# Causal attention on one core: value products of four heads in one run, the maxima's pieces spread by width, loads per head, an unrolled group loop, and the mask inside VectorE's row maximum

## What was changed

- The value products of a step's four heads are issued together; before, pieces could stand between the two pairs. The last step's products of a group follow the first scores of the next group, and likewise the turning of its sums.
- The pieces are spread over steps 2 to 35 in proportion to the queries of a step, by width, rather than five to a step.
- On VectorE, the pieces that hold the diagonal (64 of 160) are masked inside the row maximum: one instruction adds a table of 0 and -1e30 and takes the maximum. TensorE's mask product for them goes.
- A diagonal step's scores are one product of full remaining width and the mask, rather than up to three products.
- The first group's maxima are taken over whole rows, up to 2048 keys in one instruction, in all eight banks.
- q and k are loaded head by head, 48 transfers a group, as soon as the head before in that place is no longer needed.
- The group loop is written out, and the maxima after the last group are gone.

```diff
+    STEP_PAIRS = 2 * len(STEPS)
     PIECES = [(h, j, n) for h in range(HG) for j in range(TB) for n in range(0, (j + 1) * P, GT)]
-    FIRST_STEP, PER_STEP = 4, 5
-    FOUND = {n: PIECES[(n - FIRST_STEP) * PER_STEP:(n - FIRST_STEP + 1) * PER_STEP] if n >= FIRST_STEP else [] for n in range(len(STEPS))}
...
+    FIRST_STEP, LAST_STEP = 2, 35
...
+    def queries(n):
+        c, kt = STEPS[n]
+        return GT - max(kt - GP * c, 0) * P
+    def piece_width(u):
+        h, j, n = PIECES[u]
+        return min(GT, (j + 1) * P - n)
+    def spread():
+        room = sum(queries(n) for n in range(FIRST_STEP, LAST_STEP + 1))
+        cost = [piece_width(u) + P for u in range(len(PIECES))]
+        found, u, due = {n: [] for n in range(len(STEPS))}, 0, 0.0
+        for n in range(FIRST_STEP, LAST_STEP + 1):
+            due += queries(n) / room * sum(cost)
+            while u < len(PIECES) and (sum(cost[:u]) + cost[u] / 2 < due or n == LAST_STEP):
+                found[n].append(u)
+                u += 1
+        return found
+    FOUND = spread()
+    FIRST_OF_HEAD = {h: min(n for n in FOUND if any(PIECES[u][0] == h for u in FOUND[n])) for h in range(HG)}
+    FETCH_AHEAD = 4
...
+    def maxima_before(m):
+        return UNITS + (m - 1) * len(PIECES)
...
+        later_keys, masked_scores = ph.sb("later_keys", [P, GT]), ph.sb("masked_scores", [P, 2, GT])
...
+                def load(it, h):
+                    s, b, first = it % 2, it // (GROUPS // B), (it % (GROUPS // B) * HG + h) * HD
+                    for w, dst in enumerate((qT[s], kT[s])):
+                        for n, term in enumerate(TERMS):
+                            src = scratch[w, b:b + 1, term[w], first:first + HD, :].rearrange("o d t -> d o t")
+                            sp.dma_start(dst[n * HD:(n + 1) * HD, h:h + 1, :], src).then_inc(qk_in[s][h], 16)
...
+                for h in range(HG):
+                    load(0, h)
                 for k in range(2):
                     sp.dma_start(mask_in[:, k, :], ins["c_causal"][k]).then_inc(loaded, 16)
...
-                with sp.Fori(0, GROUPS // 2) as i:
-                    for s in range(2):
-                        it = i * 2 + s
-                        move_rows(1 - s, it + 1)
-                        sp.wait_ge(pv_done, (it + 1) * len(STEPS) + 1)
-                        load(s, (it + 2) % GROUPS)
-                sp.wait_ge(top_in, (GROUPS + 1) * (PARTS * 16) + 16)
+                sp.dma_start(later_keys[:, :], ins["c_later_keys"]).then_inc(loaded, 16)
+                load(1, 0)
+                move_rows(0)
+                for it in range(GROUPS):
+                    if it + 1 < GROUPS:
+                        for h in range(1, HG):
+                            sp.wait_ge(s_done, it * STEP_PAIRS + 2 * (FIRST_OF_HEAD[h] - FETCH_AHEAD))
+                            load(it + 1, h)
+                        move_rows(it + 1)
+                    if it + 2 < GROUPS:
+                        sp.wait_ge(s_done, (it + 1) * STEP_PAIRS)
+                        load(it + 2, 0)
...
+                def below_diagonal(place, s, h, j, n):
+                    width = min(GT, (j + 1) * P - n)
+                    q = qT[s][0:ROWS, h, j * P:(j + 1) * P]
+                    diagonal = n + width == (j + 1) * P
+                    last = nc.tensor.matmul(place[:, 0:width], q, kT[s][0:ROWS, h, n:n + width], start=True, stop=not diagonal)
+                    if diagonal:
+                        last = nc.tensor.matmul(place[:, width - P:width], ident[:, :], mask[:, 0, :], start=False, stop=True)
+                    return last
+                def unit(u):
+                    h, j = u // TB, u % TB
+                    if j == 0:
+                        pe.wait_ge(qk_in[0][h], LOADS * 16)
+                    if u >= 2:
+                        pe.wait_ge(max_done, u - 1)
+                    for n in range(0, (j + 1) * P, GT):
+                        last = below_diagonal(ps[:, 4 * (u % 2) + n // GT, :], 0, h, j, n)
+                    last.then_inc(score_done, 1)
...
+                def piece(m, u):
 
                     h, j, n = PIECES[u]
-                    place = ps[:, TOP_BANK + u % 2, :]
-                    q = qT[s][0:ROWS, h, j * P:(j + 1) * P]
-                    if u >= 2 or not isinstance(m, int):
-                        pe.wait_ge(max_done, m * len(PIECES) + u - 1)
-                    width = min(GT, j * P - n)
-                    if width > 0:
-                        last = nc.tensor.matmul(place[:, 0:width], q, kT[s][0:ROWS, h, n:n + width], start=True, stop=True)
-                    if width < GT:
-                        dst = place[:, j * P - n:(j + 1) * P - n]
-                        nc.tensor.matmul(dst, q, kT[s][0:ROWS, h, j * P:(j + 1) * P], start=True, stop=False)
-                        last = nc.tensor.matmul(dst, ident[:, :], mask[:, 0, :], start=False, stop=True)
-                    last.then_inc(score_done, 1)
+                    if j == 0:
+                        pe.wait_ge(qk_in[m % 2][h], (m // 2 + 1) * (LOADS * 16))
+                    pe.wait_ge(max_done, maxima_before(m) + u - 1)
+                    nc.tensor.matmul(ps[:, TOP_BANK + u % 2, 0:piece_width(u)], qT[m % 2][0:ROWS, h, j * P:(j + 1) * P],
+                                     kT[m % 2][0:ROWS, h, n:n + piece_width(u)], start=True, stop=True).then_inc(score_done, 1)
...
-                def scores(it, s, n, pair):
+                def scores(it, n, pair):
 
                     c, kt = STEPS[n]
-                    off = max(kt - GP * c, 0) * P
-                    pe.wait_ge(exp_done, it * PAIRS + 2 * n + pair + 1)
-                    for hh in range(2):
-                        h = 2 * pair + hh
-                        dst = ps[:, 2 * pair + hh, :]
+                    off, s = max(kt - GP * c, 0) * P, it % 2
+                    if it or n:
+                        pe.wait_ge(exp_done, it * STEP_PAIRS + 2 * n + pair - 1)
+                    for h in (2 * pair, 2 * pair + 1):
+                        dst = ps[:, h, :]
                         k = kT[s][:, h, kt * P:(kt + 1) * P]
-                        q = qT[s][:, h, c * GT:(c + 1) * GT]
+                        q = qT[s][:, h, c * GT + off:(c + 1) * GT]
+                        last = nc.tensor.matmul(dst[:, off:], k, q, start=True, stop=kt < GP * c)
                         if kt >= GP * c:
-                            nc.tensor.matmul(dst[:, off:off + P], k, q[:, off:off + P], start=True, stop=False)
                             last = nc.tensor.matmul(dst[:, off:off + P], ident[:, :], mask[:, 1, :], start=False, stop=True)
-                            if off + P < GT:
-                                last = nc.tensor.matmul(dst[:, off + P:], k, q[:, off + P:], start=True, stop=True)
-                        else:
-                            last = nc.tensor.matmul(dst[:, :], k, q, start=True, stop=True)
                     last.then_inc(s_done, 1)
...
-                def values(it, s, n, pair):
+                def values(it, n):
 
                     c, kt = STEPS[n]
-                    off = max(kt - GP * c, 0) * P
-                    pe.wait_ge(exp_done, it * PAIRS + 2 * n + pair + 3)
-                    if kt == 0 and pair == 0:
-                        pe.wait_ge(divided, it * CHUNKS + c + 1)
-                    for h in (2 * pair, 2 * pair + 1):
-                        last = nc.tensor.matmul(ps[h * VW:(h + 1) * VW, SUM_BANK + c % 2, off:], vs[s][:, kt, h, :], pT[(2 * n + pair) % 4][:, h % 2, off:],
+                    off, chunk = max(kt - GP * c, 0) * P, it * CHUNKS + c
+                    pe.wait_ge(exp_done, it * STEP_PAIRS + 2 * n + 2)
+                    if n == 0:
+                        pe.wait_ge(v_in, it + 1)
+                    if kt == 0 and chunk >= 2:
+                        pe.wait_ge(divided, chunk - 1)
+                    for h in range(HG):
+                        last = nc.tensor.matmul(ps[h * VW:(h + 1) * VW, SUM_BANK + c % 2, off:], vs[it % 2][:, kt, h, :], pT[(2 * n + h // 2) % 4][:, h % 2, off:],
                                                 start=(kt == 0), stop=(kt == GP * (c + 1) - 1))
-                    if pair:
-                        last.then_inc(pv_done, 1)
...
+                for u in range(UNITS):
+                    unit(u)
                 top_transposed(0)
...
-                with pe.Fori(0, GROUPS // 2) as i:
-                    for s in range(2):
-                        it = i * 2 + s
-                        pe.wait_ge(top_in, (it + 1) * (PARTS * 16) + 16)
-                        pe.wait_ge(v_in, it + 1)
-                        for n, (c, kt) in enumerate(STEPS):
-                            if n == FIRST_STEP:
-                                pe.wait_ge(qk_in[1 - s], (i + 1 + s) * (LOADS * 16))
-                            first = PER_STEP * (n - FIRST_STEP)
-                            pieces = range(first, first + len(FOUND[n]))
```

(206 more changed lines are left out.)

11 lines of the change are left out of this document (1 added, 10 removed).

## What the kernel has to compute

```python
def _L1_attn_b_ref(x, Wq, Wk, Wv, Wo):
    import jax, jax.numpy as jnp
    import numpy as np
    D_MODEL = 256
    NUM_HEADS = 16
    HEAD_DIM = D_MODEL // NUM_HEADS
    THETA = 10000.0
    B, S = (2, 512)

    def _apply_rope(t, cos, sin):
        te = t[..., 0::2]
        to = t[..., 1::2]
        re = te * cos - to * sin
        ro = te * sin + to * cos
        out = jnp.stack([re, ro], axis=-1)
        return out.reshape(t.shape)
    Bv, Sv, _ = x.shape

    def proj(W):
        return jnp.einsum('bsd,ed->bse', x, W).reshape(Bv, Sv, NUM_HEADS, HEAD_DIM).transpose(0, 2, 1, 3)
    q, k, v = (proj(Wq), proj(Wk), proj(Wv))
    pos = jnp.arange(Sv, dtype=jnp.float32)
    inv_freq = THETA ** (-jnp.arange(0, HEAD_DIM, 2, dtype=jnp.float32) / HEAD_DIM)
    ang = pos[:, None] * inv_freq[None, :]
    cos, sin = (jnp.cos(ang), jnp.sin(ang))
    q = _apply_rope(q, cos, sin)
    k = _apply_rope(k, cos, sin)
    scale = 1.0 / jnp.sqrt(jnp.float32(HEAD_DIM))
    scores = jnp.einsum('bhqd,bhkd->bhqk', q.astype(jnp.float32), k.astype(jnp.float32)) * scale
    causal = jnp.tril(jnp.ones((Sv, Sv), dtype=bool))
    scores = jnp.where(causal[None, None], scores, -jnp.inf)
    attn = jax.nn.softmax(scores, axis=-1)
    out = jnp.einsum('bhqk,bhkd->bhqd', attn, v.astype(jnp.float32))
    out = out.transpose(0, 2, 1, 3).reshape(Bv, Sv, D_MODEL)
    return jnp.einsum('bsd,ed->bse', out, Wo)
...
x = x + _L1_attn_b_ref(_layernorm(x, axis=-1), L1_attn_b_Wq, L1_attn_b_Wk, L1_attn_b_Wv, L1_attn_b_Wo)
```

## The kernel as it stood

| what | before |
|---|---|
| median of three runs | 14836.72 us |
| profiled execution | 14818.84 us |
| its span | 14816.9 us |
| first piece of the first group's maxima | 12913.5 us |
| value products, first and last start | 13032.8 and 14384.0 us |
| TensorE busy from 13600 to 13800 us | 177.48 of 200 us |
| VectorE busy from 13600 to 13800 us | 116.43 of 200 us |
| ScalarE busy from 13600 to 13800 us | 81.47 of 200 us |
| granted TensorE clock from 13600 to 13800 us | 0.95 |

### Profiler output for the unedited kernel

One profiled execution on the slowest core, in us unless ns is written; L12 is line 12 of the kernel. 1 busy time (PEld: TensorE's weight loads), 2 busy tenths in 40 slices (PEclk: granted clock), 3 DMA queues, 4 the chain that ended last, 5 costly groups with the idle time before them and its releaser, 6 DMA issues. The chain is left out here.

```text
span 14816.9 us, 232336 instructions
## 1 busy us (share of the span) xinstructions
PE 6600.0 (45%) x53605; PEld 4592.0 (31%) x53605; DVE 10244.3 (69%) x54621; ACT 8213.0 (55%) x42324; POOL 866.4 (6%) x824
## 2 busy tenths in 40 slices
PE   6222222222222222222222222246776567688887
PEld 5222222222222222222222222233444344333335
DVE  4777777777777777777777777763853983365551
ACT  4666666666666666666666666652642111133331
POOL 0000000000000000000000000000000861200000
PEclk8555555555555555555555555557996778789999
DMA  1000000000000000000100000000000000201110
GB/s 49 12 18 12 15 16 12 18 12 18 13 18 12 18 12 18 12 18 13 18 13 18 12 18 12 17 8 11 0 1 22 0 0 6 61 10 21 24 19 17
DMA packets 336648, 233.28 MB, mean 16 GB/s; under 512 B 23221, under 2 KB 319873, under 8 KB 335110
## 3 DMA queue, kind: packets, MB, share of 16 engines
q1 hardware_dynamic: 335366, 219.56, 7.9%
HBM read 193.64 MB, written 25.43 MB: 15 GB/s over the span
## 5 line engine op out<-in xcount | busy, mean ns | idle before, releaser
L515 PE MATMUL scan_p_car<-scan_hs,scan_mean_mat 32*32 32x2 f32 x16392 | 578.0, 198 | 6858.6 <-DVE scan_hb L642 6846.2
L515 PEld LDWEIGHTS scan_p_car<-scan_hs,scan_mean_mat 32*32 32x32 f32 x16392 | 402.1, 135 | 7037.5 <-DVE scan_hb L642 7025.0
L560 ACT ACTIVATE scan_act_ps<-scan_act_ps 128x64 f32<-128x64 f32 (+1 forms) x8193 | 1641.7, 200 | 64.6
L560 ACT ACTIVATE scan_act_ps<-scan_r 128x64 f32<-128x64 f32 x2048 | 466.2, 228 | 1869.9 <-DVE scan_r L639 1869.9
L542 PE MATMUL scan_p_y<-scan_c_masked,scan_hb 128*64 128x4 f32 x16384 | 1234.1, 253 | 0.0
L520 PE MATMUL scan_p_car<-scan_eps_row,ones 1*128 1x3 f32 x4102 | 1198.1, 360 | 38.7 <-DMA scan_a_log<-L_attn_a_A_log 38.5
L2378 DVE TENSOR_REDUCE attn_top_pieces<-attn_ps 128x1 f32<-128x512 f32 (+3 forms) x1440 | 824.0, 606 | 563.3 <-PE attn_ps L2261 325.4
L560 ACT ACTIVATE scan_cm<-scan_dl,scan_s 128x64 f32<-128x64 f32 x2049 | 712.1, 348 | 737.4 <-DVE scan_s L665 737.4
L542 PEld LDWEIGHTS scan_p_y<-scan_c_masked,scan_hb 128*64 128x64 f32 x16384 | 1055.4, 216 | 34.8
L639 DVE TENSOR_TENSOR scan_c<-scan_V,scan_cm 128x64 f32<-128x64 f32 x4096 | 739.8, 221 | 460.7 <-ACT scan_cm L560 413.5
L520 PEld LDWEIGHTS scan_p_car<-scan_eps_row,ones 1*128 1x128 f32 x4102 | 1020.2, 307 | 71.5 <-DMA scan_a_log<-L_attn_a_A_log 38.9
(11 more groups left out here) (451 smaller groups left out, 19876.9 us busy)
## 6 DMA issues: line engine op xcount, KB each, us to landing
scan_step_in<-scan_scratch SPq DMA_DIRECT2D x520, 256.0 KB, 6.1
attn_qT<-qk_scratch SPq DMA_DIRECT2D x60, 256.0 KB, 9.3
attn_kT<-qk_scratch SPq DMA_DIRECT2D x60, 256.0 KB, 18.7
qk_scratch<-qkv_parts SPq DMA_DIRECT2D x32, 384.0 KB, 2.5
scan_scratch<-prep_dts SPq DMA_DIRECT2D x32, 256.0 KB, 2.1
x<-L_attn_a_x SPq DMA_DIRECT2D x1, 4096.0 KB
out<-x SPq DMA_DIRECT2D x1, 4096.0 KB
filter_taps<-c_kT SPq DMA_DIRECT2D x1, 2048.0 KB
```

Of the source, the lines that this page charges most:

```text
L515: last = nc.tensor.matmul(p_car[slot][rows, 0:2], mean_mat[rows, :], hs[rows, :], start=False, stop=True)
L560: nc.scalar.activation(dst, src, func, **kw).then_inc(counts[par]["act"], 1)
```

## A guess before measuring

The prediction took VectorE as the changed kernel's bound: seven groups of 130 us (910) and a last of about 85 make 995 us against about 1358. With about 20 saved at the start, about 380 us together: 14450 us, between 14360 and 14540.

## Timing with the edit

Run time went down by 2.8%.

The changed kernel takes 14428.33 us, median of four runs (14423.11 to 14429.04), against 14840.23 us before (14822.92 to 14847.64): the ratio is 0.9723, with a 95% interval of 0.9706 to 0.974, or 412 us less. The forecast was 14450 us. The two profiled executions have spans of 14421.4 and 14816.9 us, 395.5 us apart.

What follows compares the result with a forecast made beforehand.

Steps and rivals of the forecast that it cites:

- TensorE sets the pace before, and two pairs of products cost twice what four together cost: Value products at 512 queries in the kernel before: two heads take 1.05 us, all four 1.06 us with nothing between.
- 28 us a group for joining: Joining the value products of four heads saves about 1 us each full step, about 28 us a group with narrower steps.
- The wait for loads goes, 82 us, and the 48 us at the groups' starts stay, as the maxima's rows are still moved late: Waits for the next heads' loads, 82 us in all, should go; the 48 us at groups' starts stay mostly.
- VectorE becomes the bound, 110 us nearly without gaps: In each changed group, VectorE's maxima (97 us), masked reductions (5), and sums, divisions and splits (8) make 110 us.
- the 130 us which the prediction gave a group: Length of each of seven changed groups: VectorE's 110 us, some 12 for steps without maxima, 8 of waiting; 910 us.
- The 20 us of gaps added to VectorE's time: Per changed group: some 12 us for the six steps without maxima and 8 us of waiting at the edge.
- The masked maximum costs little more: 64 maxima a group become a two-operand reduction; nearest row 691 ns at 512 against 680, so 5 us added.
- The feared 0.9 us: Strongest way to slower: the two-operand reduction costs 0.9 us more in each of 448 uses, giving 14855 us; slower 0.03.
- The last group 85 us, the start 20 us less: Last group without unneeded maxima: about 85 us at the pace of exp and scores; first group's maxima save about 20 net.

## Review

### Why the prediction was right in its time, and wrong in its bound

The measured 412 us have two main causes of the same size, and a third part at the ends of the phase. Joining the value products of four heads, so that no other product stands between them, is worth about 20 us a group: done alone in the kernel before, it took the time from 14821.6 to 14663.5 us, and with the products in pairs again the changed kernel took about 147 us more than with them joined. Loading q and k head by head is worth as much: with the 12 transfers of 256 KB back at each group's start, the changed kernel took about 139 us more, nearly all of it one wait of about 22 us a group. Together they are the 40.7 us by which a group got shorter (171.8 to 131.1 us). The ends are read from the trace alone, as no run changes them by themselves: the last group, whose maxima nobody used, and the wait for its unused loads went from 203.8 to 87.0 us, and the start of the phase from 138.6 to 116.5 us.

**TensorE sets the pace before, and two pairs of products cost twice what four together cost.** Right. At 512 queries two heads took 1.05 us in the kernel before, and four take 1.06 to 1.07 us in the changed one. The Trainium skill, "TensorEngine Tiling (Array Packing)", section "Key Properties", has the columns of the array in independent tiles that load weights and multiply in parallel; this trace agrees.

**28 us a group for joining.** The mechanism was right, the size too large. TensorE's busy time did fall by 30 us when the products were joined alone, but a group got only 21 us shorter, since 10 us came back as idle time, mostly waits for VectorE's maxima. Undone in the changed kernel, it added 25.6 us of work and 19.5 us of time.

**The wait for loads goes, 82 us, and the 48 us at the groups' starts stay, as the maxima's rows are still moved late.** Wrong in its second half. The 48 us were six unnamed gaps, two at each of the three places where a pass of the two-group loop ends. There the rows were moved at 13351.05 us and the gaps came from 13355 to 13371.6 us, while the DMA share was 1.03 to 1.07 with 3.1 MB of q and k. In the middle of a pass the same burst showed as one wait of about 20 us for the keys. A burst cost 16 to 21 us in either place, and both went; in the changed kernel TensorE waits for the rows once, 4.1 us. The gaps at a pass's end were in all likelihood waits for TensorE's own instructions, held up behind q and k: each of the six ended 1.4 to 2.3 us after a packet of 16 KB of the instruction queue q8. That is read from the trace; no run has these loads spread out with the loop kept, so how much a pass's end costs without the burst is open.

**VectorE becomes the bound, 110 us nearly without gaps.** Wrong. VectorE is busy 96 of 131 us and TensorE 116. With one more fill after each maximum VectorE was busy 13.9 us longer in a group, and the group grew by 3.5 us. With 64 mask products back on TensorE, 3.1 us of its busy time, it grew by 2.8 us. TensorE still sets the pace, with some 11 us of waits for maxima between. That the 130 us which the prediction gave a group come so near to the 131.1 measured is luck. VectorE's 110 us were 14 too many, in part because 160 maxima were counted at their mean length of 606 ns, 97 us: neighbouring maxima overlap, and the nine sets of the kernel before were busy for 824.0 us, 91.6 a set. The 20 us of gaps added to VectorE's time then made up nearly the sum of TensorE's 116 us busy and 15 idle. The Trainium skill, "TensorEngine Tiling (Array Packing)", section "PSUM Bottleneck", warns that draining PSUM can become the limit once TensorE is faster through tiling; the run with more work on VectorE shows that this kernel is not there yet.

**The masked maximum costs little more.** Right. At 512 keys the masked pass takes 686 ns and the plain maximum 687 ns (the 680 ns that the prediction set beside 691 are the median over all widths), and the read of the accumulator takes 83 ns, 5.3 us a group by its length. With the mask back on TensorE, VectorE's busy time in a group was only 0.3 us lower. The feared 0.9 us, by which the kernel would have been slower, is not there.

**The last group 85 us, the start 20 us less.** Right: 87.0 us to the next phase, and 22.1 us less, all of it behind the first maximum: from there to the first move of rows it took 111.3 us before and 88.8 after. Missed was how late the phase ended before. SyncE waited until 14411.63 us for two loads of groups that did not exist, 21 us after the last transfer was issued, and all engines stood idle: TensorE for 29.18 us ahead of the next phase, against 4.99 in the changed kernel.

```profile
14415.06 2.08 PE L2466 MATMUL attn_out_p_t<-ident,attn_out_yt 128*128 128x128 f32 x8 [29.18 <-DVE attn_out_yt L2448]
...
14020.94 2.08 PE L2515 MATMUL attn_out_p_t<-ident,attn_out_yt 128*128 128x128 f32 x8 [4.99 <-DVE attn_out_yt L2497]
```

The prediction ended the phase at about 14391 us and it ended at 14411.63; these 21 us are most of the difference between the 387 us forecast and the 412 measured.

**What had no part.** With five pieces to a step as before the change, the changed kernel had the same ratio (0.972 against 0.9723): spreading them by width brings nothing. TensorE's 32 us less in a group are the 30 of the joined products and the 3 of the mask, which leaves nothing that can be seen for the diagonal steps' scores in one product. No run tests the written-out loop by itself.

### What to carry to other kernels

Small products that use different columns of TensorE's array overlapped here only while they stood next to each other (two heads 1.05 us, four 1.06); products of another kind set between the two pairs made TensorE busy 25.6 to 30 us longer in a group. Loads should be spread over the time that they have: here a burst that filled the DMA engines stalled TensorE for 16 to 23 us, in some places under the name of the transfer and in others under no name, so look at the DMA share of the stretch and at its instruction queues before an unnamed wait is put down to something else. To tell which of two engines bounds a pair that feeds each other, give one of them more work and see how much of it shows; measure what was added by the rise in that engine's busy time and not by the lengths of the added instructions. And look at how a phase ends: waiting for transfers that nobody uses left every engine idle here.

### What the runs showed of the hardware beyond that

- After a stall TensorE ran at half its clock. In the kernel before, the granted clock fell to 0.50 (1.2 of 2.4 GHz) while TensorE stood idle from 13355 us, and it was still 0.50 from 13371.5 to 13375 us with the engine busy 3.11 of 3.50 us; just behind, still at 0.50, four heads' value products took 1.94 us, against 1.06 at the full clock. The clock over a group rises from 0.94 to 0.99 with the loads spread out. Little of the time hangs on it: with the burst back in the changed kernel the clock was 0.92, TensorE was busy 1 us longer in a group, and the group grew by 20.5 us with a wait of 22.5.
- Added work on the engine that is not the bound is nearly free, but not quite: a quarter of it showed (3.5 of 13.9 us), although VectorE idled 35 us in each group before it was added.
- Neighbouring instructions on VectorE overlap. A fill of 128 columns has a length of 165 ns and raised the busy time by 87 ns (13.9 us for 160 of them); the mean length of a maximum at 512 keys fell from 688 to 653 ns with the fills in.
